# Attention value products with the values as weights in four column groups, on an earlier context sum

**Trace summary.** The page is one execution under the profiler, slowest core; times in us unless marked ns, Lnnn a source line. Parts: engine busy times, 40 slices in busy tenths (PEclk is TensorE's granted clock), DMA queues, the critical chain, the costliest instruction groups (busy, mean ns, idle before and its releaser), DMA issues.

```text
span 424.8 us, 7581 instructions
## 1 busy us (share of the span) xinstructions
PE 333.4 (78%) x2127; PEld 270.1 (64%) x2127; DVE 272.8 (64%) x947; ACT 200.2 (47%) x624; POOL 188.2 (44%) x331
## 2 busy tenths in 40 slices
PE   2659788595999999999999999610279897979910
PEld 2448436373777887778778877510269897979910
DVE  0999745844478898989999976658614232323317
ACT  1069356273577775767676777101025442524500
POOL 3026610832133443444444422321377777777730
PEclk9969869887799999999999999655559998989975
DMA  7777003186222121221111120010028874855137
GB/s 215 179 259 245 2 24 106 42 254 191 67 80 83 56 57 57 57 57 56 49 51 52 48 81 0 1 52 2 6 75 254 270 235 155 272 169 171 56 102 219
DMA packets 55107, 46.80 MB, mean 110 GB/s; under 512 B 7663, under 2 KB 44575, under 8 KB 54943
## 3 DMA queue, kind: packets, MB, share of 16 engines
q1 hardware_dynamic: 50126, 39.94, 30.7%
q0 software_dynamic: 2560, 5.25, 4.2%
q10 hardware_dynamic: 2384, 1.18, 1.1%
HBM read 32.07 MB, written 13.11 MB: 106 GB/s over the span
## 4 chain that ended last, share of the span: by engine, by line
PE 55%; DVE 15%; POOL 10%; DMA 8%; issue 6%; SPq 3%; ACT 1%; DVEq 1%; ACTq 0%; POOLq 0%
PE bank L1194 12%; PE bank L1212 11%; POOL x L625 7%; PE bank L1200 6%; DMA ys_d<-eh_all,dest 4%; PE bank L1377 3%; PE bank L1193 3%; POOL ys_d L631 3%; PE bank L1247 3%; PE bank L1181 3%; PE bank L1369 3%; SPq L367 2%; PE bank L1270 2%; DVE pre L848 2%; DVE xn L1007 2%
## 5 line engine op out<-in xcount | busy, mean ns | idle before, releaser
L664 ACT ACTIVATE p<-bank,room 128x128 f32<-128x128 f32 x256 | 73.0, 368 | 28.2 <-DVE room L875 27.1
L767 ACT ACTIVATE room<-bank,b 128x154 f32<-128x154 f32 x128 | 39.3, 390 | 74.4 <-PE bank L1369 74.4
L1194 PE MATMUL bank<-eh_all,pre 128*128 128x512 f32 x128 | 68.9, 621 | 0.0
L1212 PEld LDWEIGHTS bank<-vv,pT 128*128 128x128 f32 x512 | 63.5, 195 | 0.0
L1212 PE MATMUL bank<-vv,pT 128*128 128x9 f32 x512 | 62.3, 249 | 0.0
L1200 PEld LDWEIGHTS bank<-ident,p 128*128 128x128 f32 x256 | 33.1, 145 | 34.5 <-issue 34.0
L658 ACT ACTIVATE pT<-bank 128x512 f32<-128x512 f32 x64 | 38.4, 601 | 35.1 <-PE bank L1200 34.8
L872 DVE TENSOR_REDUCE room<-bank 128x4 f32<-128x512 f32 x64 | 43.9, 686 | 14.3 <-PE bank L1194 12.8
L625 POOL DMA_INDIRECT x<-xn_d,tok x40 | 38.7, 967 | 18.6 <-issue 10.7
L631 POOL DMA_INDIRECT ys_d<-eh_all,dest x40 | 39.3, 982 | 13.2 <-issue 10.1
L546 POOL TENSOR_TENSOR room<-vv,room 128x128 f32<-128x128 f32 x16 | 6.5, 406 | 85.7 <-ACT room L668 85.7
(11 more groups left out here) (216 smaller groups left out, 571.9 us busy)
## 6 DMA issues: line engine op xcount, KB each, us to landing
w1r<-in_w SPq DMA_DIRECT2D x32, 256.0 KB, 3.8
w2r<-in_w SPq DMA_DIRECT2D x32, 256.0 KB, 3.5
kd<-pre SPq DMA_DIRECT2D x12, 256.0 KB, 3.6
eh_all<-kd SPq DMA_DIRECT2D x64, 48.0 KB
qd<-pre SPq DMA_DIRECT2D x16, 192.0 KB, 2.1
pre<-qd SPq DMA_DIRECT2D x64, 48.0 KB
ys_d<-ohcol SPq DMA_DIRECT2D x8, 256.0 KB, 3.0
pre<-ys_d SPq DMA_DIRECT2D x8, 256.0 KB, 5.7
```

The costliest lines, as they stand in the source:

```text
L664: ins = act.activation(p[hg % 2][:, hh, :], bank[2 + hg % 2][:, hh * T:(hh + 1) * T], ACT.Exp, bias=nm[u][:, h:h + 1])
L767: ins = act.activation(he[u % 2][:, c, :], bank[2 * (u % 2) + c // 2][:, (c % 2) * CAP:(c % 2 + 1) * CAP], ACT.Gelu, bias=b1[:, e, c:c + 1])
L1194: pe.matmul(bank[2 + hg % 2][:], qs[u][:, hg, :], kbd[u][:, :, hg, :], start=False, stop=True).then_inc(s["c_conv"], 1)
L1212: ins = pe.matmul(bank[6][:, h * (HD + 1):(h + 1) * (HD + 1)], pT[g % 2][:, hh, :], vv[:, (c - 3) // HG, h, :], start=True, stop=True)
```

**Starting point.**

| what | value |
|---|---|
| time, median of 3 | 426.16 us (425.92 to 426.8) |
| profiled execution | 426.92 us, span 424.8 us |
| PE busy | 333.4 us (78%) |
| DVE busy | 272.8 us (64%) |
| ACT busy | 200.2 us (47%) |
| POOL busy | 188.2 us (44%) |
| chain through the band products (L1181), two batch rows apart | at 172.78 us and at 195.31 us |
| last score product on the chain (L1194) | at 263.24 us |

**Task.**

```python
x = x + tanh(g_xattn) * xattn(layernorm(x), ctx)
x = x + tanh(g_ffn) * ffn(layernorm(x))
# xattn
attn = einsum('bhqd,bhkd->bhqk', q, k) * scale
kernels = softmax(kp)                       # 3x3 per batch row and head, from cc = sum(eh * aw) of the context
attn = conv3x3(where(mask, 0, attn), kernels)
p = softmax(where(mask, -inf, attn))
out = einsum('bhqk,bhkd->bhqd', p, v)
out = out.reshape(B, T, D) @ proj_W + proj_b
# ffn
w, top_i = top_k(softmax(xt @ gate_w + gate_b), 2)   # 32 experts, capacity 154 tokens each
y = sum_k w * (gelu(xe @ w1 + b1) @ w2 + b2)
```

**Modification.** The value product swaps its operands: 32 consecutive columns of the values are the weights, put into one of four groups of 32 columns of the array (one group per head of the step), and the 128 columns of transposed p are streamed. The result is transposed, so ScalarE copies it from the bank once per batch row, TensorE transposes it back in four blocks into bank 0, and VectorE adds the band from there. Several stages of the pipeline move by a step or a batch row to fit. Further: the context sum is copied out after half of x is normalised, with half of the row transposes behind it; the key buffers are cleared by transfers from a tile of zeros instead of by GpSimd; the tap-weighted queries have two buffers; key rows 4 to 15 are stored inside the pipeline; GpSimd adds the projection's bias row by row in the pipeline.

```diff
         qs = [flat[:, FREE + u * 512:FREE + (u + 1) * 512].rearrange("p (g t) -> p g t", g=HG) for u in range(2)]
-        qtap = flat[:, FREE + 1024:FREE + 1024 + SHIFT3 * T].rearrange("p (k t) -> p k t", k=SHIFT3)
+        qtap = [flat[:, FREE + 1024:FREE + 1024 + SHIFT3 * T].rearrange("p (k t) -> p k t", k=SHIFT3),
+                in_room("causal", [128, SHIFT3, T])]
         prod = flat[:, FREE + 1408:FREE + 1408 + 4 * (T + 2)].rearrange("p (l t) -> p l t", l=4)
...
                 sp.wait_ge(s["c_qt"], 3 * b + 3)
-                sp.dma_start(qd[b].rearrange("k p t -> p k t"), qtap).then_inc(s["st_qd"], 16)
+                sp.dma_start(qd[b].rearrange("k p t -> p k t"), qtap[b % 2]).then_inc(s["st_qd"], 16)
...
                 keys(b, b)
-            for b in range(2):
-                put_queries(b)
-                queries(b, b)
+            put_queries(0)
+            queries(0, 0)
+            put_queries(1)
+            queries(1, 1)
             sp.wait_ge(s["v_sb"], B // 4)
...
                              vv[lo:hi].rearrange("p b h d -> p (b h d)")).then_inc(s["ld_v1"], 16)
-            for j in range(1, B // 4):
-                put_keys(j)
             for b in range(B):
...
                     put_queries(b + 2)
+                if 1 <= b + 1 < B // 4:
+                    put_keys(b + 1)
+                if b + 2 < B:
                     sp.wait_ge(s["c_conv"], (b + 1) * HG)
...
                     load_w2(sp, u)
+            sp.wait_ge(s["pads"], 2)
+            sp.wait_ge(s["ehcopy"], B + QUAD)
+            for u in range(2):
+                sp.dma_start(flat[:, FREE + u * 512:FREE + (u + 1) * 512], zeros).then_inc(s["zero_bg"], 16)
             sp.wait_ge(s["pads"], 3)
+            background = eh_all[:].rearrange("p b c -> p (b c)")
+            for u in range(8):
+                sp.dma_start(background[:, u * 512:(u + 1) * 512], zeros).then_inc(s["zero_bg"], 16)
+            sp.wait_ge(s["zero_bg"], 160)
             sp.wait_ge(s["flag"], 1)
...
                     keep_rows(pool, b - 4, u)
+                if there(b - 1, B):
+                    add_projb(pool, b - 1)
                 if u == 1 and there(b - 7, B):
...
             products(0)
-            add_projb(pool)
             run_causal(pool, step)
...
             pool.memset(kflat[:, 0:B * ROW + 4:ROW], 0.0).then_inc(s["pads"], 1)
+            pool.memset(vflat[:, B * H * (HD + 1):], 0.0)
             pool.memset(vv[:, :, :, HD:HD + 1], 1.0).then_inc(s["pads"], 1)
-            pool.memset(flat[:, FREE:FREE + 1024], 0.0)
             pool.memset(prod[:], 0.0)
             pool.wait_ge(s["seq_pe"], 3)
-            pool.memset(bandw[:, (BAND + 1) * BW:], 0.0)
-            pool.memset(eh_all[:], 0.0).then_inc(s["pads"], 1)
+            pool.memset(bandw[:, (BAND + 1) * BW:], 0.0).then_inc(s["pads"], 1)
...
                         band_scores(b + 1, 1 - u)
+                if hg == 2 and there(b - 1, B):
+                    act.wait_ge(s["c_pv"], b * HG)
+                    wait(act, s["c_o4"], b - 1)
+                    act.activation(oT4, bank[6][:], ACT.Copy).then_inc(s["c_o4sb"], 1)
...
-            for j in range(4):
-                rows_copy(j)
+            rows_copy(0)
+            rows_copy(1)
             qk_copy(0)
...
             qk_copy(1)
+            rows_copy(2)
+            rows_copy(3)
             act.wait_ge(s["seq_dve"], 6)
...
                 if r == 0:
-                    wait(dve, s["st_qd"], 16 * b)
+                    wait(dve, s["st_qd"], 16 * (b - 1))
                     if b % 4 == 0:
...
                     if r == 0:
-                        ins = dve.tensor_scalar(qtap[:, k, :], src, w, None, ALU.mult)
+                        ins = dve.tensor_scalar(qtap[b % 2][:, k, :], src, w, None, ALU.mult)
                     else:
-                        ins = dve.scalar_tensor_tensor(qtap[:, k, :], src, w, qtap[:, k, :], ALU.mult, ALU.add)
+                        ins = dve.scalar_tensor_tensor(qtap[b % 2][:, k, :], src, w, qtap[b % 2][:, k, :], ALU.mult, ALU.add)
                 ins.then_inc(s["c_qt"], 1)
...
             def step(c, b, hg, u):
+                if hg == 0 and there(b - 3, B):
+                    n = b - 3
+                    dve.wait_ge(s["c_proj"], b - 2)
+                    dve.wait_ge(s["x_ready"], n + 1)
+                    if there(b - 5, B):
+                        dve.wait_ge(s["c_lg"], b - 4)
+                    dve.scalar_tensor_tensor(x1[:, n, :], bank[7][:, T:T + D], gates[:, 0:1], x[:, n, :],
+                                             ALU.mult, ALU.add).then_inc(s["c_x1"], 1)
+                if hg == 0 and there(b - 5, B):
+                    logits(dve, b - 5, 1 - u)
                 if there(c, B * HG):
...
                     query_taps(b + 2, hg)
-                if hg == 2 and there(b - 1, B):
+                if hg == 3 and there(b, B):
+                    dve.wait_ge(s["c_nm"], c + 1)
+                    dve.tensor_tensor(bsub[u], band[u], nm[u].rearrange("p (o h) -> p o h", o=1).broadcast_to([128, 2, H]),
+                                      ALU.add).then_inc(s["c_bsub"], 1)
+                if hg == 3 and there(b - 1, B):
                     w = 1 - u
-                    dve.wait_ge(s["c_pv"], b * HG)
+                    dve.wait_ge(s["c_o4"], b)
                     dve.wait_ge(s["c_tail"], b)
-                    ov = bank[6][:, 0:H * (HD + 1)].rearrange("p (h d) -> p h d", d=HD + 1)
-                    dve.tensor_tensor(rsum[:], ov[:, :, HD], dband[w], ALU.add)
-                    dve.tensor_tensor(o[:], ov[:, :, 0:HD], ovband[w], ALU.add).then_inc(s["c_o"], 1)
+                    ov = bank[0][:].rearrange("p (g h x) -> p h g x", g=HG, h=GHEADS)
+                    dve.tensor_tensor(rsum[:].rearrange("p (h g) -> p h g", g=HG), ov[:, :, :, HD],
+                                      dband[w].rearrange("p (h g) -> p h g", g=HG), ALU.add)
+                    dve.tensor_tensor(o[:].rearrange("p (h g) d -> p h g d", g=HG), ov[:, :, :, 0:HD],
+                                      ovband[w].rearrange("p (h g) d -> p h g d", g=HG), ALU.add).then_inc(s["c_o"], 1)
                     dve.wait_ge(s["c_o"], b)
...
                                       ALU.mult).then_inc(s["c_osb"], 1)
-                if hg == 3 and there(b, B):
-                    dve.wait_ge(s["c_nm"], c + 1)
-                    dve.tensor_tensor(bsub[u], band[u], nm[u].rearrange("p (o h) -> p o h", o=1).broadcast_to([128, 2, H]),
-                                      ALU.add).then_inc(s["c_bsub"], 1)
-                if hg == 3 and there(b - 2, B):
-                    dve.wait_ge(s["c_proj"], b - 1)
-                    if isinstance(b, int) and b == 2:
-                        dve.wait_ge(s["x_ready"], B // 4)
-                    if there(b - 4, B):
-                        dve.wait_ge(s["c_lg"], b - 3)
-                    n = b - 2
-                    dve.scalar_tensor_tensor(x1[:, n, :], bank[7][:, T:T + D], gates[:, 0:1], x[:, n, :],
-                                             ALU.mult, ALU.add).then_inc(s["c_x1"], 1)
-
-                if there(b - 3, B):
-                    stage = (row_stats, row_mean, normalise, transposed)[hg]
+
+                if hg < 3 and there(b - 3, B):
+                    stage = (row_stats, row_mean, normalise)[hg]
                     stage(dve, b - 3, 1 - u)
-                if there(b - 4, B):
-                    if hg == 3:
-                        logits(dve, b - 4, u)
-                        if u == 1:
-                            choose(dve, b - 5, 0)
+                if hg == 1 and there(b - 4, B):
+                    transposed(dve, b - 4, u)
+                if hg == 1 and u == 0 and there(b - 6, B):
+                    choose(dve, b - 6, 0)
                 if hg == 2 and u == 0 and there(b - 6, B):
...
             dve.wait_ge(s["x_rstd"], 1)
-            for j in range(4):
-                normalise_x(4 * j, 4 * j + 4)
+            normalise_x(0, 4)
+            normalise_x(4, 8)
...
             dve.tensor_scalar(flag[:], bank[4][:, 0:1], 0.0, None, ALU.is_equal).then_inc(s["flag"], 1)
+            normalise_x(8, 12)
             dve.wait_ge(s["seq_pe"], 4)
...
             done(dve.tensor_scalar(row16[:, 3:4], kmv[:, 1:2], EPS, None, ALU.add))
+            normalise_x(12, 16)
             dve.wait_ge(s["seq_act"], 4)
...
                 wait(pe, s["c_band"], b)
+                wait(pe, s["c_xcsb"], b - 4)
                 for lag in (0, 3, 2, 1):
...
                     if g == 0:
-                        wait(pe, s["c_o"], b)
+                        wait(pe, s["c_o4sb"], b)
                         if b == 0:
...
                         h = hh * HG + g
-                        ins = pe.matmul(bank[6][:, h * (HD + 1):(h + 1) * (HD + 1)], pT[g % 2][:, hh, :], vv[:, (c - 3) // HG, h, :],
+                        first = ((c - 3) // HG * H + h) * (HD + 1)
```

(90 more changed lines are left out.)

**After the run.** The kernel now needs 4.2% less time.

The changed kernel takes 407.56 us (median of 4 runs, 406.22 to 412.18) against 426.19 us (425.92 to 426.8): ratio 0.958, 95% interval 0.950 to 0.966. The forecast of 408.5 us stands; the terms that it was summed from do not. The changed kernel was measured a second time beside the experiments, where before takes 425.89 us: its median there is 410.53 us, and 410.02 us without the one of its four runs that falls in a slower state.

A forecast was written before the change was run, and what follows sets the result against it. TensorE was full (29.99 of 30 us), with VectorE next to limit rows at 10.3 to 10.7 us. Sum: 426.2 - 10 (rows) - 9 (ahead of pipeline) + 1.5 (drain) = about 408.5 us, 8 in 10 between 400 and 418.

The forecast's parts named there:

- The value products overlap in their column groups, 0.38 us a step: TensorE's swapped value products: at most 47 ns per 128-column record, 0.38 us for a step's eight, against 0.79 us before.
- VectorE stops the rows at 10.3 to 10.7 us, 0.7 us less each, 10 us in all: Pipeline rows of 11.27 us: TensorE could reach 10.1, VectorE needs 10.3; 0.7 us times 15 rows, about 10 us saved.
- has room: In the pipeline, ScalarE was expected to fit its additional copy of some 0.6 us per batch row.
- 8 to 10 us ahead of the pipeline: Before the pipeline: earlier context-sum copy, shorter stretched taps and shorter query-store wait behind nine key stores together save 8 to 10 us.
- two smaller terms: Ahead of the pipeline: earlier context-sum copy, about 3 us off 7.55, and taps stretched to 3.25 us becoming shorter.
- Taps stretched to 3.25 us beside GpSimd's clearing: VectorE's taps ahead of the pipeline, said to be stretched to 3.25 us beside GpSimd's clearing, would shorten.
- The drain gives back 1 to 2 us: At the pipeline's drain, the later stages of routing would cost 1 to 2 us of the gain.
- 430 us, slower: Rival: column groups don't overlap or VectorE's later waits close a loop; 13 us lost against 9 gained; slower by over 0.2%: 0.05.

**Why the total was right and its terms were not.**

**The main cause.** The change made the kernel 18.6 us faster (426.2 to 407.6 us) by what it does around the attention pipeline, not by its value product. With the early parts alone (key stores moved into the pipeline, second tap buffer, early context sum, clearing by transfers, bias row by row) the kernel took 409.8 us; measured beside it, the changed kernel took 410.5 and the kernel before 425.9. With the stores' order and the second tap buffer alone it took 413.9 against 426.5: 12.5 us. Before, issuing nine key stores held SyncE's queue for 10.23 us with the third batch row's query store behind them, and VectorE, which waited for that store, did nothing from 92.9 to 100.6 us. The early context sum alone gave 2.8 us (423.6). The clearing by transfers and the bias row by row were not run alone; by difference from the 16 us of all early parts, less than 1 us is left for them, which is within the spread of the runs.

**"The value products overlap in their column groups, 0.38 us a step": right.** The eight records of a step take 0.36 us where they took 0.79.

**"VectorE stops the rows at 10.3 to 10.7 us, 0.7 us less each, 10 us in all": this step failed.** With the swapped product and its moved stages alone the kernel took 424.1 us against 425.9, and the thirteen batch rows from row 2 to row 15 (each from its first row maximum on VectorE) take 145.8 us against 145.9. TensorE worked 11.6 us less in them and idled 11.5 us. The ceiling was VectorE's average share, 0.912 of a full pipeline, and it failed in two ways.

The first is a ring of waits that the change builds. In eleven of the thirteen rows of the changed kernel's trace the chain of waits runs through VectorE, ScalarE and TensorE, as in this one (start us, us, what):

```profile
180.42 0.61 DVE room L901
...
181.26 0.67 ACT p L677 x3
...
182.54 0.27 ACT room L659
...
182.82 0.27 ACT room L659
...
183.12 0.61 ACT room L690
...
183.76 0.42 PE bank L1237 x8
```

VectorE's row maximum, the exponentials (L677), ScalarE's three shift copies (L659), then its copy of the sum (L690), and only then the next row's first value product, as the bank must be empty. With that copy ahead of the shift copies the kernel took 401.2 us, about 9 us less. Of this 7.2 us lie in the thirteen rows, some 4.3 us of them seen at full clock and some 2.9 us beside two stretches at half clock that only the changed kernel had there. The forecast had said that the copy of 0.6 us "has room": by ScalarE's busy share it had, by its place in the queue it had not.

The second is VectorE itself. It chooses experts for two rows at a time, in two halves. Before, the halves fell in two successive rows; the moved stages put both into one. The windows view of two successive rows, before and then after at full clock (stretch, length, busy us with instructions of PE, PEld, DVE, ACT, POOL, clock, DMA share, GB/s):

```profile
178.57:190.72 12.15, 12.14 (x84) 9.70 (x84) 10.70 (x40) 7.81 (x27) 4.81 (x12) 1.00 0.22 63
190.72:201.11 10.39, 10.39 (x72) 8.15 (x70) 9.98 (x39) 7.82 (x27) 5.26 (x14) 1.00 0.16 48
```

```profile
211.02:223.72 12.70, 10.84 (x92) 6.79 (x90) 11.73 (x45) 8.51 (x28) 5.24 (x13) 1.00 0.17 50
223.72:233.95 10.23, 9.65 (x78) 6.15 (x71) 8.94 (x34) 8.09 (x27) 5.69 (x15) 1.00 0.19 53
```

VectorE is busy 10.7 and 10.0 us before, 11.7 and 8.9 us after. In the other two of the thirteen rows, rows of the choice at full clock, the chain of the changed kernel stays on VectorE from one row maximum to the next row's (212.99 to 223.80 us). With the copy moved first these rows keep 12.7 us while the others fall to 9.7. So an average of 10.3 us hides two different rows. No kernel was run that has the copy first and the halves apart again, so what the bunching costs is not shown.

**"8 to 10 us ahead of the pipeline": the mechanism was right, the size was not.** With the early parts alone the kernel took 16 us less. The stall behind the key stores was priced together with two smaller terms at less than its own length. Before, batch row 1's first row maximum started at 92.0 us and its second at 101.5, and with the stores' order and the second buffer alone the stretch from the first maximum to row 2 shortened by 10.0 us, from 29.1 to 19.1. The early context sum was put at 3 us and gave 2.8.

**"Taps stretched to 3.25 us beside GpSimd's clearing": wrong neighbour.** The clearing ran from 50.75 to 54.38 us. Beside the stretched taps GpSimd ran the bias addition of all rows (GpSimd's timeline before, then VectorE's):

```profile
75.78 5.12 POOL L519 TENSOR_TENSOR x<-x,projb 128x512 f32<-128x512 f32 x4
```

```profile
75.57 6.21 DVE L848 SCALAR_TENSOR_TENSOR pre<-room,taps,pre 128x128 f32<-128x128 f32 x6
```

Six tap operations took 6.21 us there; after, with the bias added row by row inside the pipeline, six take 2.17 us:

```profile
74.32 2.17 DVE L867 SCALAR_TENSOR_TENSOR room<-room,taps 128x128 f32<-128x128 f32 x6
```

**"The drain gives back 1 to 2 us": missed, it gave nothing back.** From batch row 15's first row maximum to GpSimd's first gather of tokens for the experts it is 46.8 us against 48.9. The 2 us go with the swap and its moved stages: with these alone it is 46.7 us, with the early parts alone 49.5.

**"430 us, slower", the other side named in the prediction**, had two conditions. That the groups don't overlap was false. That VectorE's later waits close a loop between the engines was near the truth, though the wait on the chain is ScalarE's copy; it cost only the swap's own gain, so the sum stayed far below 430 us. The total came out near 408.5 us by luck: 10 us missing in the rows stood against some 7 us more than forecast ahead of them and 3 to 4 us more at the drain.

**What to carry to other kernels.**

Read the ceiling of a pipeline from its chain through one period, not from the busy share of the next engine: TensorE's 11.6 us saved became 11.5 us idle, until one ScalarE instruction changed places with three others. Where a copy frees the only buffer of a busy engine, put it first in its engine's step. Look at each row of a period too: work that was spread over two rows and is moved into one makes that row the longest. And price a one-time stall by the time from the last work before it to the first after it: here one queue's nine issues were worth more than the operation the change is named for.

**What the hardware showed that I had not expected.**

VectorE was held up beside GpSimd for about the length of a whole GpSimd instruction. The normalisation of x, by its line's view before and after (ns min/median/max):

```profile
L1007 DVE TENSOR_SCALAR xn<-x,mean,rstd x16: 326/335/3755, 46.9 to 55.2; 128x128 f32<-128x128 f32 x16
```

```profile
L1028 DVE TENSOR_SCALAR xn<-x,mean,rstd x16: 325/339/341, 50.6 to 59.7; 128x128 f32<-128x128 f32 x16
```

One of the sixteen took 3.76 us before, and GpSimd's clearing beside it took 3.63 us (GpSimd's timeline); after, with the clearing done by transfers, none is over 0.34 us:

```profile
50.75 3.63 POOL L596 MEMSET eh_all<- 128x4096 f32 x1
```

With only the stores' order and the second tap buffer changed, the clearing (3.54 us) fell beside another VectorE operation, a copy out of a bank, and that one took 3.50 us where it took 0.41 before. The Trainium skill, "SBUF — State Buffer", section "Terms", says that VectorE and GpSimd take turns at one pair of ports, and that the loser is blocked for the full instruction. The 3.76 us agree with that, and so do the stretched taps, six in 6.21 us beside GpSimd's additions of some 1.3 us each.

The granted clock of TensorE fell to half (1.2 GHz) for two stretches of 3.4 us inside the pipeline in both traces of the changed kernel (0.98 over the thirteen rows), after TensorE had begun to idle in each row; with the swap and its moved stages alone it fell once (0.99). It stayed full over these rows in the kernel before and with the early parts alone, where TensorE is never idle there. With the copy moved first TensorE still idled 6.5 us in those rows, and the clock stayed full. Each such stretch made its own row 0.9 to 1.2 us longer, and the row behind it up to 0.6 us. In the same two traces the clock was also lower ahead of the pipeline (0.78 from 34 to 52 us, against 0.91 before and with the copy first); the copy-first kernel has the same code there, and the trace with only the stores' order and the second tap buffer changed has 0.78 too. The context sum's products start there at 50.5 to 51.4 us, against 46.5 to 47.0 us in the three traces at 0.91. What sets the clock there was not settled; the difference is some 3.7 us of a run.
